# Routing weights spread by DMA and multiplied in ahead of the up product, in the L0 expert stages

### What is the reference?

```python
def _L0_ffn_ref(layer_input, gate_w, w_gate_up, w_down, shared_w_gate, shared_w_up, shared_w_down, shared_gate_w):
    # HIDDEN 128, MOE_FF 64, SHARED_FF 352, NUM_EXPERTS 16, TOP_K 2
    x = layer_input.reshape(-1, D)
    shared = jax.nn.silu(x @ shared_w_gate.T) * (x @ shared_w_up.T) @ shared_w_down.T
    shared = shared * jax.nn.sigmoid(x @ shared_gate_w.T)
    probs = jax.nn.softmax((x @ gate_w.T).astype(jnp.float32), axis=-1)
    rw, sel = jax.lax.top_k(probs, TOP_K)
    rw = rw / rw.sum(axis=-1, keepdims=True)
    combine = jnp.zeros((N, NUM_EXPERTS), x.dtype).at[jnp.arange(N)[:, None], sel].set(rw)
    gu = jnp.einsum('nd,edf->nef', x, w_gate_up)
    g, h = jnp.split(gu, 2, axis=-1)
    h = jax.nn.silu(g) * h
    expert_out = jnp.einsum('nef,efd,ne->nd', h, w_down, combine)
    return (expert_out + shared).reshape(B, S, D)
```

### What was edited?

The combine matrix of a group is transposed, written to DRAM by one DMA, and each pair's two rows are read back by two DMAs that broadcast them to 64 partitions each, into a ring of three SBUF buffers. The nine spreading matmuls and the low part of the combine matrix are gone. ScalarE writes the silu back into the gate bank; VectorE multiplies it by the weights, then by the up bank. The preparation of the next group is moved to other items and uses the two PSUM banks that have come free. The zero fill of `slot_rows`, one DMA of 19 MB at the start, becomes 24 DMAs issued between the groups of the first stage.

```diff
+CB_RING = 3
+        FT, CT = bank[5], bank[7]
 ...
+            def spread_group(g, f):
+                r, p = GROUPS * f + g, g % 2
+                rows_of = comb_rows[p * (E0 + 1):(p + 1) * (E0 + 1), :]
+                sp.wait_ge(s_ct, r + 1)
+                sp.dma_start(rows_of, combT[:, p, :]).then_inc(s_cw[p], 16)
+                sp.wait_ge(s_cw[p], 16 * (r // 2 + 1))
+                for k in range(PAIRS + 1):
+                    if k >= CB_RING:
+                        sp.wait_ge(s_t, r * N0 + k - CB_RING + 1)
+                    elif r:
+                        sp.wait_ge(s_t, r * N0 if k == CB_RING - 1 else (r - 1) * N0 + PAIRS - 1 + k)
+                    for h in (0, 1):
+                        e = min(2 * k + h, E0)
+                        sp.dma_start(spread[h * F0:(h + 1) * F0, k % CB_RING, :], rows_of[e:e + 1, :].broadcast_to([F0, GTOK]))\
+                            .then_inc(s_cb[k % CB_RING], 16)
 ...
-            sp.dma_start(slot_rows[:].rearrange("(p n a) c -> p n (a c)", p=P, a=ROW_RING * TILES // BLOCKS), zeros).then_inc(s_zero, 16)
+            for g in range(1, GROUPS):
+                spread_group(g, 0)
+                for n in range(g - 1, EMPTY, GROUPS - 1):
+                    sp.dma_start(empty[:, n, :], zeros).then_inc(s_zero, 16)
+            for g in range(GROUPS):
+                spread_group(g, 1)
 ...
             def ffn0(m, r, g, p, nxt, to):          # GpSimd
                 for k in range(N0):
-                    if k == 7 and nxt:
+                    if k == 5 and nxt:
                         route_exp(nxt[2])
-                    if k == 1 and nxt:
+                    if k == 0 and nxt:
                         power(s_ve, s_rstd, m + 1, 1 - p)
 ...
                 for k in range(N0):                 # ScalarE
-                    A(work[0:M, 0, slot0(p, k), :], GATE[(p + k) % 2][0:M, :], ACT.Silu).then_inc(s_silu, 1)
+                    G = GATE[(p + k) % 2][0:M, :]
+                    A(G, G, ACT.Silu).then_inc(s_silu, 1)
                     if k:
                         high(k - 1)
 ...
-                    if nxt and k == 4:
-                        take_xT(mn, pn)
-                    if nxt and k == 10:
-                        take_comb(r0, rn, mn, pn)
+                    if nxt and k == 2:
+                        take_xT(mn, pn, FT)
+                    if nxt and k == 8:
+                        take_comb(r0, rn, mn, pn, CT)
 ...
                 if k >= 2 or not is_first(r):       # TensorE, up0
-                    pe.wait_ge(s_silu, r * N0 + k - 1)
+                    pe.wait_ge(s_t, r * N0 + k - 1)
                 three(GATE[(p + k) % 2][0:M, :], up_w(w0h, k, True), up_w(w0l, k, True), xh[:, p, :], xl[:, p, :],
                       True, True).then_inc(s_gate, 1)
                 if k >= 2 or not is_first(r):
-                    pe.wait_ge(s_t, r * N0 + k - 1)
+                    pe.wait_ge(s_u, r * N0 + k - 1)
                 three(UP[(p + k) % 2][0:M, :], up_w(w0h, k, False), up_w(w0l, k, False), xh[:, p, :], xl[:, p, :],
                       True, True).then_inc(s_up, 1)
-            def spread0(m, r, p, k):
-                MM(CB2[(p + k) % 2][:], sel[:, k, :], combT[:, p, :], start=True, stop=True).then_inc(s_cb, 1)
 ...
                 for k in range(N0):                 # TensorE, back0
-                    if k + 1 < N0:
-                        spread0(m, r, p, k + 1)
                     if k + 2 < N0 + last:
                         up0(m, r, p, k + 2)
                     if k:
                         down0(r, p, k - 1)
                     elif not is_first(g):
                         down0(r - 1, 1 - p, N0 - 1)
                     if k == 1 and not is_first(g):
                         out_T(s_yT, r)
-                    if nxt and k == 2:
-                        pe.wait_ge(s_xo, m + 1)
-                        front_T(mn, pn)
-                    if nxt and k == 4:
-                        logits0(mn, rn, pn)
-                    if nxt and k == 9:
-                        comb_T(r0, rn)
+                    if nxt and k == 1:
+                        front_T(mn, pn, FT)
+                    if nxt and k == 3:
+                        logits0(mn, rn, pn, FT)
+                    if nxt and k == 7:
+                        comb_T(r0, rn, CT)
 ...
             def comb_parts(ch, s, src, w):          # VectorE
-                ch.mark(V.tensor_scalar(cm[:, :, 0:w], src, 0.5, None, ALU.mult))
-                yield
-                ch.need()
-                V.scalar_tensor_tensor(cm[:, :, LO:LO + w], src, 0.5, cm[:, :, 0:w].bitcast(F32), ALU.mult,
-                                       ALU.subtract).then_inc(s["comb"], 1)
+                V.tensor_scalar(cm[:], src, 0.5, None, ALU.mult).then_inc(s["comb"], 1)
+                yield
 ...
                 for k in range(N0):                 # VectorE, back0
+                    kc = min(k, PAIRS)
                     dve.wait_ge(s_silu, r * N0 + k + 1)
-                    dve.wait_ge(s_up, r * N0 + k + 1)
-                    V.tensor_tensor(S, S, UP[(p + k) % 2][0:M, :], ALU.mult).then_inc(s_t, 1)
+                    dve.wait_ge(s_cb[kc % CB_RING], 16 * 2 * ((PAIRS + 1) // CB_RING * r + kc // CB_RING + 1))
+                    V.tensor_tensor(S, GATE[(p + k) % 2][0:M, :], spread[0:M, kc % CB_RING, :], ALU.mult).then_inc(s_t, 1)
                     if nxt:
                         if k == 0:
                             some(ahead, 1)
-                        if k == 2:
+                        if k == 1:
                             norm_of(mn, gn, pn)
-                        if k >= 6:
-                            some(routing, 2)
+                        if k >= 4:
+                            some(routing, 3)
 ...
-                    dve.wait_ge(s_cb, r * (PAIRS + 1) + min(k, PAIRS) + 1)
+                    dve.wait_ge(s_up, r * N0 + k + 1)
                     dve.wait_ge(s_t, r * N0 + k + 1)
 ...
-                    V.tensor_tensor(U, S, CB2[(p + min(k, PAIRS)) % 2][0:M, :], ALU.mult).then_inc(s_u, 1)
+                    V.tensor_tensor(U, S, UP[(p + k) % 2][0:M, :], ALU.mult).then_inc(s_u, 1)
                     if nxt and k == 0:
                         all_of(ahead)
                     if k == 2 and (not isinstance(g, int) or g > 0):
                         add_out(g - 1, m)
-                    if nxt and k == 4:
-                        split(mn, pn)
-                    if nxt and k >= 5:
-                        some(routing, 2)
-                    if nxt and k == 9:
+                    if nxt and k == 2:
+                        split(mn, pn, FT)
+                    if nxt and k >= 3:
+                        some(routing, 3)
+                    if nxt and k == 6:
                         all_of(routing)
```

More of the change, by code:

```diff
@@ L49 @@
 ROW_RING = 3
+EMPTY = 24
 ROW = D + 4
+CB_RING = 3
 REC = 4 * H1 + 8
@@ L87, in program @@
     y_rows = nc.dram_tensor("y_rows", (Y_ROWS, D), F32)
+    comb_rows = nc.dram_tensor("comb_rows", (2 * (E0 + 1), GTOK), F32)
     x_dram = x_in.rearrange("a (b p) d -> p (a b) d", p=P)
@@ L153, in program @@
             pass
-        with nc.sbuf_tensor("sel_raw", [64, PAIRS + 2, P], F32) as sel_raw:
-            pass
-        sel = sb("sel", [64, PAIRS + 2, P], F32R)
+        spread = sb("spread", [P, CB_RING, GTOK])
+        sel_raw = sb("sel_raw", [64, P])
+        sel = sb("sel", [64, P], F32R)
         xn = sb("xn", [P, 2, TILES, D])
@@ L161, in program @@
             pass
-        combT = sb("combT", [64, 2, GTOK], F32R)
+        combT = sb("combT", [E0 + 1, 2, GTOK])
         with nc.sbuf_tensor("xg", [P, XG_RING, BLOCKS, ROW], F32) as xg:
@@ L178, in program @@
         gates = sb("gates", [P, 3, 2 * TILES])
-        cm = sb("cm", [P, TILES, P], F32R)
+        cm = sb("cm", [P, TILES, E0 + 1])
         hold = sb("hold", [P, 2])
@@ L198, in program @@
         Y0, CB, TB, RB = bank[4], bank[5], bank[6], bank[6]
-        CB2 = [bank[5], bank[7]]
+        FT, CT = bank[5], bank[7]
         def cst(name, rows=P):
@@ L227, in program @@
         s_up, s_silu, s_t, s_u, s_uh, s_ul, s_dn = (sem("s0_" + n) for n in ("up", "silu", "gated", "scaled", "high", "low", "down"))
-        s_gate, s_cb = sem("s0_gate"), sem("s0_comb_bc")
+        s_gate = sem("s0_gate")
+        s_cw = [sem(f"s0_comb_rows_written{p}") for p in (0, 1)]
+        s_cb = [sem(f"s0_comb_spread{b}") for b in range(CB_RING)]
         s_row0, s_zero = sem("s_row_ring_zero"), sem("s_slot_rows_zero")
@@ L359, in _ @@
             sp.dma_start(small0[:], small_in[:, ATTN0_AT:]).then_inc(s_small2, 16)
+            def spread_group(g, f):
[13 more added lines that the diff above has]
+                            .then_inc(s_cb[k % CB_RING], 16)
+            spread_group(0, 0)
             sp.dma_start(experts_raw[:, :, H1:2 * H1], w1_in.rearrange("p (e c) -> p e c", e=E1)).then_inc(s_raw1, 16)
@@ L364, in _ @@
             sp.wait_ge(s_row0, 1)
```

(73 more changed lines are left out.)

### What did one profiled run look like?

The page is one execution under the profiler, slowest core; times in us unless marked ns, Lnnn a source line. Parts: engine busy times, 40 slices in busy tenths (PEclk is TensorE's granted clock), DMA queues, the critical chain, the costliest instruction groups (busy, mean ns, idle before and its releaser), DMA issues.

```text
span 1278.3 us, 17034 instructions
## 1 busy us (share of the span) xinstructions
PE 1062.9 (83%) x4796; PEld 785.6 (61%) x4796; DVE 903.4 (71%) x2728; ACT 614.6 (48%) x1199; POOL 639.9 (50%) x583
## 2 busy tenths in 40 slices
PE   4999999978889999999765479999278863999990
PEld 3777777646666777777544267777156652777770
DVE  6888877868887887887544357777469863677774
ACT  4445444444444445444311046766256630666663
POOL 2555555533324555555457715655404675356661
PEclk9999999989998999999855579999689985999995
DMA  9940000000000000000001357674410114676736
GB/s 318 417 191 1 0 0 0 1 0 1 1 1 1 1 1 0 0 0 0 1 33 49 115 198 245 217 246 156 123 34 20 37 43 141 217 244 208 245 115 212
DMA packets 44855, 122.47 MB, mean 96 GB/s; under 512 B 8240, under 2 KB 21168, under 8 KB 38896
## 3 DMA queue, kind: packets, MB, share of 16 engines
q1 hardware_dynamic: 34800, 100.92, 22.2%
q0 software_dynamic: 9984, 20.73, 5.2%
HBM read 30.92 MB, written 42.27 MB: 57 GB/s over the span
## 4 chain that ended last, share of the span: by engine, by line
PE 35%; DVE 12%; POOL 11%; DMA 8%; issue 7%; ACT 6%; DVEq 0%; POOLq 0%; ACTq 0%; SPq 0%
PE bank L775 8%; PE bank L776 7%; PE bank L777 7%; DMA y_rows<-ysb,to_row 6%; POOL slot_rows L489 6%; POOL y_rows L509 5%; PE bank L781 3%; PE bank L838 2%; DVE lo L1756 1%; PE bank L1021 1%; ACT work L653 1%; DVE xn L1217 1%; DMA y_pairs<-y_rows 1%; DVE work L1464 1%; PE bank L1116 1%
## 5 line engine op out<-in xcount | busy, mean ns | idle before, releaser
L454 POOL TENSOR_TENSOR lo<-work,hi 128x512 fp32r<-128x512 f32 (+1 forms) x176 | 226.1, 1284 | 234.3 <-ACT hi L584 234.2
L509 POOL DMA_INDIRECT y_rows<-ysb,to_row x184 | 186.4, 1013 | 162.1 <-DVE ysb L1725 118.2
L584 ACT ACTIVATE hi<-work 128x512 fp32r<-128x512 f32 (+1 forms) x176 | 111.1, 631 | 115.5 <-DVE work L1415 115.2
L775 PE MATMUL bank<-xh,w_high 128*128 128x512 f32 (+1 forms) x352 | 155.8, 443 | 1.7 <-ACT work L590 1.5
L489 POOL DMA_INDIRECT slot_rows<-row,pos x128 | 125.1, 977 | 60.3 <-issue 34.6
L590 ACT ACTIVATE work<-bank 128x512 f32<-128x512 f32 (+1 forms) x176 | 102.7, 593 | 107.3 <-PE bank L777 107.3
L1400 DVE TENSOR_TENSOR work<-work,bank 128x512 f32<-128x512 f32 (+1 forms) x176 | 120.1, 683 | 47.1 <-ACT work L590 38.8
L1756 DVE TENSOR_TENSOR lo<-work,hi 128x512 fp32r<-128x512 f32 x184 | 126.8, 691 | 21.8 <-ACT hi L655 18.1
L776 PE MATMUL bank<-xl,w_high 128*128 128x512 f32 (+1 forms) x352 | 140.0, 398 | 0.0
L777 PE MATMUL bank<-xh,w_low 128*128 128x512 f32 (+1 forms) x352 | 140.0, 398 | 0.0
L653 ACT ACTIVATE work<-bank,staged 128x512 f32<-128x512 f32 x184 | 129.6, 705 | 8.4 <-PE bank L777 8.1
(11 more groups left out here) (220 smaller groups left out, 2367.3 us busy)
## 6 DMA issues: line engine op xcount, KB each, us to landing
staged<-experts SPq DMA_DIRECT2D x46, 1028.0 KB, 5.0
slot_rows<-row SPq DMA_DIRECT2D x1, 19008.0 KB, 51.5
xg<-slot_rows SPq DMA_DIRECT2D x46, 264.0 KB, 4.0
y_pairs<-y_rows SPq DMA_DIRECT2D x16, 512.0 KB, 5.1
experts_raw<-w_all SPq DMA_DIRECT2D x2, 2048.0 KB, 14.0
y_rows<-ysb,to_row POOLq DMA_INDIRECT x184, 2.4
w_raw<-w_all SPq DMA_DIRECT2D x4, 520.0 KB, 7.4
slot_rows<-row,pos POOLq DMA_INDIRECT x128, 2.3
```

What stands on the lines that cost most here:

```text
L454: nc.gpsimd.tensor_tensor(lo[0:M, n, :], work[0:M, 1, n, :], hi[0:M, n, :].bitcast(F32), ALU.subtract).then_inc(s_ul, 1)
L509: nc.gpsimd.indirect_dma_start(y_rows[:], bass.IndirectOffsetOnAxis(to_row[:, t % 4, b:b + 1], 0), ysb[:, t % 2, b, :], None).then_inc(m_s ...
L584: A(hi[0:M, n, :], work[0:M, 1, n, :], ACT.Copy).then_inc(s_uh, 1)
L775: MM(dst, w_hi, x_hi, start=start, stop=False)
```

### What were the times without the change?

| | |
|---|---|
| time, median of 3 runs | 1282.54 us (1281.3 to 1282.67) |
| profiled execution | 1280.07 us, span 1278.3 us |
| busy in the span: TensorE, VectorE, ScalarE, GpSimd | 1062.9 (83%), 903.4 (71%), 614.6 (48%), 639.9 us (50%) |
| high part by ScalarE (L584), mean of one | 631 ns |
| low part by GpSimd (L454), mean of one | 1284 ns |
| first and second product by VectorE (L1400, L1415), mean of one | 683, 682 ns |
| DMA busy share from 100 to 300 us | 0.00 |

### What was expected?

TensorE bound the kernel before; afterwards 9.6 us of waits beside VectorE's 24 were to add 2.8 in 14 groups (+39), two last groups returning about 3 each, two starts costing some 4 each: about +40, predicted 1318 us, range 1255 to 1350.

### Did it help?

Change in run time: +7.4%.

The changed kernel takes 1374.99 us against 1281.92, a ratio of 1.0741 (95% interval 1.0713 to 1.0769): 93 us slower. The forecast was slower too, by 36.

What follows compares the result with a forecast made beforehand.

Steps and rivals of the forecast that it cites:

- That TensorE set the pace and nine spreading matmuls were worth 4.7 us of TensorE in a group: L0 expert stages: TensorE busy throughout a group; each spreading matmul costs 0.52 us, so removing nine saves 4.7 per group.
- That the new order of the products couples the engines more tightly: PSUM banks held until VectorE's first and second products, so up matmuls of item k+2 wait for VectorE's item k; unsized.
- That the earlier placement makes VectorE wait for its suppliers: Next group's steps, two items earlier with less distance between maker and taker, cause waits within 9.6 us per group.
- logits: VectorE asks behind item 3 while TensorE has an up and a down product ahead: about 2.1 us idle per group.
- exponent: Placed behind the low part of item 4: some 1.4 us idle per group.
- silu (mostly the one behind the combine copy): Combine copy ahead of ScalarE's ninth silu: about 2.5 us per group.
- transposed output: Wait for the transposed output in the next group's preparation: about 0.7 us per group.
- split of the normed input into high and low part: Wait for the split in the next group's preparation: about 1.0 us per group.
- rstd (the layer norm's scale): Wait for rstd in the next group's preparation: about 0.6 us per group.
- the turn of the group: Passage from one group to the next: about 1.3 us per group.
- the trip through DRAM charged only at the two starts: The two starts pay some 4 us each for the weights' trip through DRAM.
- The other side: Stalls overlap, TensorE stays fed, 16 groups each keep 2.5 of 4.7 us: 1243 us; chance of faster 0.24.

### Why the direction was right and the size wrong

**Main cause.** The routing weights of a group now travel through DRAM before its first product can start: 6.6 us from the end of their copy out of PSUM to their use, in the turn from one group to the next that was followed (6.2 to 8.5 in all sixteen groups), 2.85 of it from the issue of the write to the issue of the first read and 3.70 for issue and landing of the reads. With the preparation of the next group left where it was among the 11 items of a group, nothing hides the trip: VectorE stood 7.6 to 8.3 us at each turn, and the kernel took 1372.7 us, against 1271.5 with the same placement when the DMAs read rows of another matrix that lie ready in DRAM: 101 us. That is the price of the whole dependence, since ready rows also spare VectorE the 1.3 us that it waits for the copy itself. The change also moves the preparation one or two items earlier, which cuts VectorE's wait at the turn to 2.8 to 3.6 us (5.2 at one), but buys the same time back in stalls: without the trip the early placement took 1339.2 us against 1271.5 for the old one, and with the trip both placements end at the same time within the noise, at 1375.0 and 1372.7. So undoing the trip alone gave back 36 us, undoing the placement alone 2, both together 103.

**That TensorE set the pace and nine spreading matmuls were worth 4.7 us of TensorE in a group: right in kind, a little dear as a price.** TensorE was busy for all of a group's 30.5 us. Taking nearly all of these matmuls out of the kernel before, with VectorE's waits for them and nothing else, gave 1234.0 us, a ratio of 0.9636 (0.9611 to 0.9660), brought a group from 30.5 to 28.0 us, and TensorE's busy time in it to 26.6: about 4.0 less, 0.44 for a matmul and not 0.52. The forecast put TensorE's work without them at 24.4 us, from a stretch of 28.80 that is shorter than a group. TensorE's remaining waits in that kernel are for steps of VectorE, which is busy 24.7 of the 28.0.

**That the new order of the products couples the engines more tightly: right in sign.** It holds the gate bank until the first product and the up bank until the second. With the trip taken away and the old placement, TensorE waited some 23 us from 65 to 270 us of the run for these two products, where the kernel before shows no wait in six groups, and the changed kernel took 1271.5 us where the kernel before without its matmuls took 1234.0; of 46 us to be had some 8 to 10 are left. VectorE's wait for the logits was 8.2 us in six turns against 4.4, that for the silu 18.7 against 7.1. These two kernels also differ in where the weights are read and in the DMAs that run beside them, so the 37 us are the coupling and that together; they were not divided further.

**That the earlier placement makes VectorE wait for its suppliers: right, and most waits came out near the forecast.** Forecast and mean of six turns, in us: logits 2.1 and 2.6, exponent 1.4 and 1.6, silu (mostly the one behind the combine copy) 2.5 and 3.0, transposed output 0.7 and 1.6, split of the normed input into high and low part 1.0 and 0.8, rstd (the layer norm's scale) 0.6 and 0.4. These waits alone made the kernel slower: without the trip it still took 57 us more than the kernel before. So the direction was not luck.

**The step that failed: the turn of the group, sized at 1.3 us, and the trip through DRAM charged only at the two starts, 4 us each.** At every other turn the forecast let the spread rows arrive in time. In the trace they end the wait: VectorE stands 3.0 us there in the mean of six turns of the first stage, and 58.0 us in all 16 groups. At the starts the first product came 5.8 us later than in the kernel before in the first stage, and 5.2 us later behind the copy in the second, instead of 4 each. Where the forecast charged 8 us for the trip, taking it away gave back 36: that is 28 of the 57 us missed. A further 9 are a slip in the sum: 24 of work and 9.6 of waits are 33.6 us, 3.1 above 30.5 and not 2.8, and with 8 for the starts and 6 given back at the ends the terms come to +45, where +36 was forecast. The other 20 or so remain without the trip, in a group of 34.8 us instead of 33.6: VectorE's longer waits come to 10.6 us there instead of 9.6, with the logits at 2.5 for 2.1 and the transposed output at 1.2 for 0.7, and the rest was not divided. Fourteen groups at 37.1 - 30.5 = 6.6 us make 92 us; with 11 for the starts and less what the two last groups give back (2.6 and 4.6) that is 96, which is how far the changed kernel is behind at the end of its second L0 stage. Some 4 of it come back in the later stages.

**The other side, stalls that overlap and leave 2.5 of 4.7 us in each group, 1243 us:** near what the kernel before shows without its matmuls (1234.0). No kernel that fetched the weights through DRAM came near it; the better of the two took 1372.7.

### What carries over to other kernels?

Before a small matmul that spreads data is replaced by DMA, the way from the last step that makes the data to the first that uses it is to be added up, both DMAs and their issue included, and set against the slack at that place. Here some 4 us of busy TensorE in a group, of which 2.5 could be had, were traded for 6.6 us of latency at the turn. Moving the makers earlier is no free cure where engines wait for one another: each step that is asked for sooner than its suppliers deliver becomes a stall of the engine that asks. And two causes that hide each other are not found by undoing one: here the trip was worth 36 us with the steps early and 101 with them late, so the kernels with either, both and neither were all needed.

### What did the runs show of the hardware?

**A VectorE product with both inputs in SBUF and a GpSimd subtraction held each other up; products with one input in PSUM did not.** In the kernel without the trip, with the steps late and the old order of the products, the product of 512 columns with both inputs in SBUF took 0.67 to 1.8 us, the long ones while GpSimd's subtraction (1.28 to 1.30 us when alone) ran. The products with a PSUM input took at most 0.70 us in every trace, and in the changed kernel, where all have one, GpSimd's subtraction never took more than 1.36 us. So the new order, which leaves each product one input in PSUM, was 13 us ahead without the trip and with the steps late (1271.5 against 1284.6), where VectorE is busy 80% of the time or more; with the steps early, where waits rule, the old order with its looser bank waits was 13 us ahead (1326.6 against 1339.2); that the bank waits are the reason there was not tested apart. The Trainium skill ("SBUF — State Buffer", section "SBUF: two separate sides") says that VectorE and GpSimd share a pair of SBUF ports under an exclusive lock, taken also by a VectorE operation with two SBUF inputs when GpSimd reads SBUF, and that the loser waits for the whole instruction. The trace agrees: a product with two SBUF inputs that started at 210.43, just behind a GpSimd subtraction's start at 210.38, took 1.79 us and ended 0.54 us after the subtraction. The other way round, a subtraction that started at 194.05, just behind such a product's start at 194.01, took 1.79 us as well:

```profile
194.01 0.69 DVE L1419 TENSOR_TENSOR work<-work,spread 128x512 f32<-128x512 f32 x1
...
194.05 1.79 POOL L482 TENSOR_TENSOR lo<-work,hi 128x512 fp32r<-128x512 f32 x1 [1.29 <-ACT hi L612]
```

**TensorE's granted clock was lower where TensorE stood idle more.** It was 1.00 over one group of the kernel before without its matmuls, and 0.88 and 0.94 in two neighbouring groups of the changed kernel. In the changed kernel's timeline of TensorE, after 2.19 us of idle:

```profile
165.40 0.80 PE L804 MATMUL bank<-xh,w_high 128*128 128x512 f32 x1 [2.19 <-DVE work L1420]
165.99 0.63 PE L805 MATMUL bank<-xl,w_high 128*128 128x512 f32 x1
166.42 0.63 PE L806 MATMUL bank<-xh,w_low 128*128 128x512 f32 x1
```

Matmuls start 0.43 us apart here at a granted clock of 0.50, the 1.2 GHz level; from 206.20 to 214.80, a stretch without gaps at 1.00, they start 0.23 apart, the 2.4 GHz level. The group with the clock at 0.88 took 39.4 us, the one at 0.94 took 35.1. How much of the loss is the clock was not isolated. The lower clock goes away with the longer waits (from 70 to 240 us it was 0.91 in the changed kernel, 0.93 without the trip, 1.00 without the trip and with the steps late), and waits are dear without it: with no trip, the steps early and the old order of the products the clock was 0.98 in that stretch, and a group still took 34.1 us against 30.5 in the kernel before.
